# Scores of a second attention in 64x64 array tiles, its keys and queries stored without zero blocks

### What is the reference?

```python
# x: (16, 56, 256), ctx: (16, 1500, 64); everything float32
# 1. attention, 16 heads of 128
q, k, v = (einsum('bsd,hed->bhse', x, W) for W in (W_Q, W_K, W_V))
scores = where(causal, -1e9, einsum('bhse,bhme->bhsm', q, k) / sqrt(128))
x = layernorm(x + einsum('bhse,hde->bsd', softmax(scores) @ v, W_O))

# 2. second attention, 16 heads of 16; keys and values come from ctx.
#    The mask is causal, so only the first 56 rows of ctx count.
qh = heads(x @ Wq.T)                                  # (16, 16, 56, 16)
kh, vh = (heads(t) for t in split(ctx @ Wkv_expand.T, 2, axis=-1))
scores = where(tril, einsum('bhqd,bhkd->bhqk', qh, kh) / 4, min)
x = layernorm(x + merge(softmax(scores) @ vh) @ Wout.T)

# 3. mixture of 8 low-rank experts (rank 64), weights from a small hidden layer
alpha = softmax(relu(x @ W1 + b1) @ W2 + b2)
x = layernorm(x + einsum('bsk,bskd->bsd', alpha, U @ (V @ x)))
```

### What was edited?

Scores: before, a pair's 4 score matmuls take 128 rows of `k2` against 120 columns of `q2`; `q2` holds both sequences of a pair with blocks of zeros, so that each row half meets its own sequence and heads. After, `q2` and `k2` hold no such blocks, and 8 matmuls work on 64 rows and 56 columns each, one for every quarter of the array (row half, column half) and group g. The mask is put down by 4 matmuls in such quarters in place of 2 full ones. DVE takes the maximum and the subtraction for both halves in one instruction each. POOL no longer clears `q2`; ACT alone evicts the queries, in one instruction.

Keys: DVE alone spreads them, 4 tensor_scalar instructions of 128x448 for each n in place of 2 of 64x896 on DVE and 2 on POOL.

Context: the low weights `wk_l`, `wv_l` fill 128 rows instead of 64, so `latent_keys` and `latent_values` use 128 rows in both of their matmuls (the second also multiplies the low part of the context with the low weights).

Clearing `v2` on POOL moves from the start of the kernel to the end of the first group.

```diff
-        wk_l = sb("wk_l", [XL, GP, P], F32R)
+        wk_l = sb("wk_l", [P, GP, P], F32R)
-        wv_l = sb("wv_l", [XL, D], F32R)
-        k2 = sb("k2", [P, GP, 2, PAIRS, HG, S])
+        wv_l = sb("wv_l", [P, D], F32R)
+        k2 = sb("k2", [P, GP, NB, HG, S])
-        q2 = flat(v)[:, 0:GP * 2 * PAIRS * ROWS].rearrange("p (g y a n) -> p g y a n", g=GP, y=2, a=PAIRS)
+        q2 = flat(v)[:, 0:GP * N].rearrange("p (g n) -> p g n", g=GP)
...
 # POOL
-            pool.memset(v2[:], 0.0).then_inc(consts, 1)
-            def expand_keys(n):
-                pool.wait_ge(keys_staged, n + 1)
-                g, c = n % GP, n // GP
-                for r in range(2):
-                    pool.tensor_tensor(k2[0:SLOT, g, r, 4 * c:4 * c + 4, :, :],
-                                       key_blocks(n, 0, r), head_blocks(0), ALU.mult).then_inc(k2_pool, 1)
             group(0, first=True)
+            pool.memset(v2[:], 0.0).then_inc(v2_zeroed, 1)
+            pool.wait_ge(v2_zeroed, 1)
             with pool.Fori(1, NG) as g:
...
-            pool.wait_ge(z_ready, 2 * NH)
-            pool.memset(q2, 0.0).then_inc(q2_zeroed, 1)
...
 # ACT, evac_q2
-                for odd in range(1 if n < 2 else 2):
-                    rows = slice(SLOT * odd, SLOT * (odd + 1))
-                    src = b_qk[n % 2][rows, 0:HALF].rearrange("p (a r m) -> p a r m", r=2, m=S)
-                    for r in range(2):
-                        ins = act.copy(q2[rows, g, r ^ odd, 4 * c:4 * c + 4, SLOT * r:SLOT * r + S], src[:, :, r, :])
-                ins.then_inc(q2_act, 1)
+                act.copy(q2[:, g, c * HALF:(c + 1) * HALF], b_qk[n % 2][:, 0:HALF]).then_inc(q2_evac, 1)
...
 # DVE, expand_keys (its evac_q2, 4 instructions in all, is gone)
-                for r in range(2):
-                    dve.tensor_tensor(k2[SLOT:P, g, 1 - r, 4 * c:4 * c + 4, :, :],
-                                      key_blocks(n, 1, r), head_blocks(1), ALU.mult).then_inc(k2_dve, 1)
+                for h in range(HG):
+                    dve.tensor_scalar(k2[:, g, 8 * c:8 * c + 8, h, :],
+                                      staged(n).rearrange("p (b m) -> p b m", m=S), hmask[:, h:h + 1], None,
+                                      ALU.mult).then_inc(keys_spread, 1)
...
 # PE
-                pe.matmul(b_vo[n % 2][:, 0:HALF], wk_l[:, g, :], ctx_hl[0:XL, batches, 0:S],
+                pe.matmul(b_vo[n % 2][:, 0:HALF], wk_l[:, g, :], ctx_hl[:, batches, 0:S],
...
-                    mm = pe.matmul(dst, hi, wv_l[:], start=False, stop=True)
+                    mm = pe.matmul(dst, hl, wv_l[:], start=False, stop=True)
...
 # PE, scores2
-                for half in range(2):
-                    if p > 0:
-                        pe.wait_ge(sub2_done, 2 * p + half - 1)
-                    pe.matmul(b_z[:, half, :].rearrange("p (a m) -> p a m", m=SLOT)[:, :, 0:S], ident_b[:],
-                              mask[:, :, 0:S], start=True, stop=False, skip_group_check=True)
-                    for y in range(2):
-                        dst = b_z[0:ROWS, half, y * D:(y + 1) * D].rearrange("p (h m) -> p h m", m=SLOT)
-                        mm = pe.matmul(dst[:, :, 0:S],
-                                       q2[:, half, y, p, :], k2[:, half, y, p, :, :], start=False, stop=True,
-                                       skip_group_check=True)
-                    mm.then_inc(s2_ready, 1)
+                pe.wait_ge(q2_evac, 2 * (p // 4) + 2)
+                if p > 0:
+                    pe.wait_ge(sub2_done, p)
+                for odd, r in ((odd, r) for odd in range(2) for r in range(2)):
+                    rows = slice(SLOT * odd, SLOT * (odd + 1))
+                    pe.matmul(b_z[SLOT * r:SLOT * (r + 1), odd, :].rearrange("p (a m) -> p a m", m=SLOT)[:, :, 0:S],
+                              ident_b[rows, rows], mask[rows, :, 0:S], start=True, stop=False, skip_group_check=True)
+                for g, odd, r in ((g, odd, r) for g in range(GP) for odd in range(2) for r in range(2)):
+                    rows = slice(SLOT * odd, SLOT * (odd + 1))
+                    b = 2 * p + r
+                    dst = b_z[SLOT * r:SLOT * r + S, odd, g * D:(g + 1) * D].rearrange("p (h m) -> p h m", m=SLOT)
+                    mm = pe.matmul(dst[:, :, 0:S], q2[rows, g, b * S:(b + 1) * S], k2[rows, g, b, :, :],
+                                   start=False, stop=True, skip_group_check=True)
+                    if g == GP - 1 and r == 1:
+                        mm.then_inc(s2_ready, 1)
```

More of the change, by code:

```diff
@@ L151, in build @@
         zeroed, consts, still_zero = sem("zeroed"), sem("consts"), sem("still_zero")
+        v2_zeroed = sem("v2_zeroed")
         x_hi_act, x_hi_dve, x_lo = sem("x_hi_act"), sem("x_hi_dve"), sem("x_lo")
@@ L163, in build @@
         ctx_hi, ctx_lo = sem("ctx_hi"), sem("ctx_lo")
-        keys_ready, keys_staged, k2_dve, k2_pool = (
-            sem("keys_ready"), sem("keys_staged"), sem("k2_dve"), sem("k2_pool"))
+        keys_ready, keys_staged, keys_spread = sem("keys_ready"), sem("keys_staged"), sem("keys_spread")
         values_ready, values_placed = sem("values_ready"), sem("values_placed")
@@ L171, in build @@
         xT_ready, xT_hi, xT_lo = sem("xT_ready"), sem("xT_hi"), sem("xT_lo")
-        q2_zeroed, p2_zeroed = sem("q2_zeroed"), sem("p2_zeroed")
-        q2_ready, q2_act, q2_dve = sem("q2_ready"), sem("q2_act"), sem("q2_dve")
+        p2_zeroed = sem("p2_zeroed")
+        q2_ready, q2_evac = sem("q2_ready"), sem("q2_evac")
         s2_ready, max2_done, sub2_done, exp2_done, sum2_done, recip2_done = (
@@ L209, in staged @@
             return flat(xraw)[:, n * HALF:(n + 1) * HALF]
[L211 to L218, removed]
         def value_bank(n):
@@ L363, in group @@
                             split_lo(O_, half(O_, h), g * 2 + h + 1)
[L364 to L367, removed]
+                    if not first:
                         norm(s)
             group(0, first=True)
+            pool.memset(v2[:], 0.0).then_inc(v2_zeroed, 1)
+            pool.wait_ge(v2_zeroed, 1)
             with pool.Fori(1, NG) as g:
@@ L470, in place_values @@
                 act.wait_ge(values_ready, n + 1)
+                act.wait_ge(v2_zeroed, 1)
                 b = 2 * n
@@ L573, in _ @@
             place_values(4)
-            act.wait_ge(q2_zeroed, 1)
             evac_q2(0)
@@ L617, in exp2 @@
             def exp2(p):
-                act.wait_ge(sub2_done, 2 * p + 2)
+                act.wait_ge(sub2_done, p + 1)
                 act.activation(p2[p % 3][0:ROWS, :, 0:S], p2[p % 3][0:ROWS, :, 0:S], ACT.Exp,
@@ L764, in group @@
                                 (ctx_hl, ctx_hl, ctx_raw, slice(XL, 2 * XL)),
-                                (wk_l, wk_h, wk_raw, slice(0, XL)), (wv_l, wv_h, wv_raw, slice(0, XL)))):
+                                (wk_l, wk_h, wk_raw, slice(0, P)), (wv_l, wv_h, wv_raw, slice(0, P)))):
                             dve.wait_ge(ctx_hi, n + 1)
@@ L813, in evac_xT @@
                                   dst[0][:, :, cols].bitcast(F32), ALU.subtract).then_inc(xT_lo, 1)
[L815 to L822, removed]
             def first_norm(j):
@@ L838, in _ @@
             first_norm(3)
-            dve.wait_ge(q2_zeroed, 1)
-            evac_q2(0)
             normalize(0, 3)
-            evac_q2(1)
             evac_xT(2, x1)
@@ L899, in recip2, with max2, sub2 @@
                 dve.reciprocal(rinv2[0:ROWS, p % 2, :], rs2[0:ROWS, p % 2, :]).then_inc(recip2_done, 1)
[L901 to L911, removed]
+            scores_of = b_z[0:ROWS, :, :].rearrange("p a (h m) -> p (a h) m", m=SLOT)[:, :, 0:S]
+            def max2(p):
+                dve.wait_ge(s2_ready, 2 * p + 2)
+                dve.tensor_reduce(mx2[0:ROWS, p % 2, :], scores_of, AX_X, ALU.max).then_inc(max2_done, 1)
+            def sub2(p):
                 if p >= 3:
                     dve.wait_ge(t2_ready, p - 2)
-                dve.wait_ge(max2_done, 2 * p + half + 1)
-                dve.tensor_tensor(p2[p % 3][0:ROWS, heads, 0:S], half_scores(half),
-                                  mx2[0:ROWS, p % 2, heads].unsqueeze(2).broadcast_to([ROWS, 8, S]),
+                dve.wait_ge(max2_done, p + 1)
+                dve.tensor_tensor(p2[p % 3][0:ROWS, :, 0:S], scores_of,
+                                  mx2[0:ROWS, p % 2, :].unsqueeze(2).broadcast_to([ROWS, XH, S]),
                                   ALU.subtract).then_inc(sub2_done, 1)
@@ L938, in _ @@
                     dve.wait_ge(w_lo[O_], 2 * NG + 2)
[L939 to L942, removed]
+                max2(u)
+                sub2(u)
                 if u >= 3:
@@ L1163, in latent_values @@
                 elif n == 7:
-                    pe.wait_ge(q2_act, 3)
+                    pe.wait_ge(q2_evac, 3)
                 for i in range(2):
                     b = 2 * n + i
-                    hl, hi = (ctx_hl[0:k, b:b + 2, :].rearrange("p b m -> p (b m)")[:, 0:ROWS] for k in (P, XL))
```

(28 more changed lines are left out.)

### What did one profiled run look like?

One profiled execution on the slowest core, in us unless ns is written; L12 is line 12 of the kernel. 1 busy time (PEld: TensorE's weight loads), 2 busy tenths in 40 slices (PEclk: granted clock), 3 DMA queues, 4 the chain that ended last, 5 costly groups with the idle time before them and its releaser, 6 DMA issues.

```text
span 320.5 us, 7967 instructions
## 1 busy us (share of the span) xinstructions
PE 303.9 (95%) x3297; PEld 256.1 (80%) x3297; DVE 158.0 (49%) x318; ACT 157.7 (49%) x329; POOL 115.8 (36%) x127
## 2 busy tenths in 40 slices
PE   6999988799999999999999999999999899999993
PEld 2677867578988887998888898888887788787782
DVE  3860699830224440113333022442888899565565
ACT  3484654542057754036764205773456657525351
POOL 8210399980026630014641002666342444301111
PEclk9999999999999999999999999999999999999998
DMA  6971000034000160000043000011000000000011
GB/s 217 259 238 71 2 3 2 1 92 173 2 2 2 31 235 0 2 0 2 2 127 139 0 2 2 2 28 42 0 0 2 0 3 2 2 2 0 0 58 58
DMA packets 8927, 14.47 MB, mean 45 GB/s; under 512 B 3008, under 2 KB 6592, under 8 KB 8896
## 3 DMA queue, kind: packets, MB, share of 16 engines
q1 hardware_dynamic: 8896, 14.00, 13.8%
HBM read 13.08 MB, written 0.92 MB: 44 GB/s over the span
## 4 chain that ended last, share of the span: by engine, by line
PE 73%; DVE 13%; ACT 4%; issue 4%; POOL 3%; DMA 1%; POOLq 0%; SPq 0%; ACTq 0%; DVEq 0%
PE b_vo L995 29%; PE b_qk L995 20%; PE b_z L1065 4%; PE b_st L1050 4%; DVE k L748 3%; PE b_z L995 3%; PE b_st L995 2%; PE b_z L1247 2%; PE b_st L1031 2%; POOL w_l L335 2%; DMA xraw<-xT 1%; PE b_st L1260 1%; PE b_vo L1315 1%; DVE raw L915 1%; DVE rs L894 1%
## 5 line engine op out<-in xcount | busy, mean ns | idle before, releaser
L335 POOL TENSOR_TENSOR w_l<-raw,w_h 128x256 fp32r<-128x256 f32 (+1 forms) x50 | 50.3, 1012 | 89.7 <-ACT w_h L428 89.7
L995 PE MATMUL b_qk<-xt_h,w_h 128*128 128x448 f32 x128 | 48.9, 382 | 1.3 <-ACT qT L443 1.3
L995 PE MATMUL b_qk<-xt_h,w_l 128*128 128x448 f32 x128 | 46.9, 366 | 0.0
L995 PE MATMUL b_qk<-xt_l,w_h 128*128 128x448 f32 x128 | 46.9, 366 | 0.0
L710 DVE TENSOR_REDUCE mx<-b_st 120x8 f32<-120x448 f32 x16 | 10.0, 624 | 60.4 <-PE b_st L1050 60.4
L443 ACT COPY qT<-b_qk 128x448 f32<-128x448 f32 x32 | 17.2, 537 | 40.2 <-PE b_qk L995 38.4
L735 DVE TENSOR_TENSOR acc<-b_vo,acc 128x512 f32<-128x512 f32 (+1 forms) x16 | 10.0, 624 | 51.9 <-PE b_vo L995 51.9
L995 PE MATMUL b_vo<-w_h,z_h 128*128 128x256 f32 x112 | 31.8, 284 | 0.3 <-POOL w_l L335 0.3
L328 POOL TENSOR_TENSOR probn<-prob,rinv 120x448 f32<-120x448 f32 x16 | 15.9, 996 | 43.0 <-DVE rinv L722 43.0
L995 PE MATMUL b_vo<-w_l,z_h 128*128 128x256 f32 x112 | 31.3, 280 | 0.0
L995 PE MATMUL b_vo<-w_h,z_l 128*128 128x256 f32 x112 | 31.3, 280 | 0.0
(11 more groups left out here) (168 smaller groups left out, 683.7 us busy)
## 6 DMA issues: line engine op xcount, KB each, us to landing
raw<-weights SPq DMA_DIRECT2D x18, 512.0 KB, 4.2
xraw<-xT SPq DMA_DIRECT2D x2, 448.0 KB, 4.5
acc<-x SPq DMA_DIRECT2D x1, 896.0 KB, 5.8
raw<-weights SPq DMA_DIRECT2D x2, 384.0 KB, 6.9
out<-acc SPq DMA_DIRECT2D x3, 256.0 KB, 2.2
ctx_raw<-ctxT SPq DMA_DIRECT2D x2, 238.0 KB, 7.7
raw<-weights SPq DMA_DIRECT2D x2, 128.0 KB, 3.3
av<-wk SPq DMA_DIRECT2D x1, 128.0 KB, 6.6
```

Of the source, the lines that this page charges most:

```text
L335: pool.tensor_tensor(cols(w_l), cols(raw), cols(w_h).bitcast(F32), ALU.subtract).then_inc(w_lo[m], 1)
L995: last = pe.matmul(out_, a, b, start=(start and n == 0), stop=(stop and n == len(steps) - 1), **kw)
```

### How long did it take before?

| what | value |
|---|---|
| median of 3 runs | 322.57 us (322.16 to 322.73) |
| the profiled execution | 322.2 us, span 320.5 us |
| PE / weight loads / DVE / ACT / POOL busy | 95% / 80% / 49% / 49% / 36% |
| mean granted TensorE clock | 0.997 |
| chain that ended last | PE 73%, DVE 13%, ACT 4%, issue 4%, POOL 3% |
| DVE waits for the scores from PE, 236 to 272 us | 3.6 us, 9 times |
| starts of the 128x256 projection matmuls into `b_vo` | 0.12 us apart |
| clearing of `v2` on POOL (L321) | 6.71 to 10.23 us |
| DVE evicting queries (L821), at 234.14 and 235.32 us | 0.70 us each time |

### Faster or slower?

Run time went down by 2.5%.

| | before | after |
|---|---|---|
| time | 322.38 us median of 4 (322.16 to 322.73) | 314.4 us median of 4 (313.28 to 315.39) |
| ratio | | 0.9749, 95% interval 0.9714 to 0.9784 |
| the profiled execution | 322.2 us, span 320.5 us | 315.39 us, span 313.2 us |
| PE / weight loads / DVE / ACT / POOL busy | 95% / 80% / 49% / 49% / 36% | 93% / 79% / 49% / 50% / 30% |
| mean granted clock | 0.997 | 0.994 |

The account below looks back on a forecast made before the run. Three stretches were taken to bound the time: first group, PE work at 217 to 236 us with DVE's norm close behind, and the pair loop's ring. Gains 0.9 + 4 + 2.9 + 2.4 = 10.2 us gave 312.4 us, range 308.5 to 316.5.

Parts of the forecast that it names:

- The start: Start of the kernel: the v2 clearing on POOL no longer overlaps a DVE cast (2.51 us, twin 0.39); 0.9 us gained.
- The first group: 0 to 65 us, heads 2 and 3: most of PE's 4 us idle goes, context matmuls get cheaper; 4 us gained.
- behind the group: The v2 clearing on POOL, moved after the first group, stops overlapping the early DVE cast; counted as 0.9 us.
- POOL is free: First group: with four tensor_scalar on DVE at about 2.2 us per n, POOL is relieved and PE's idle mostly goes.
- The context matmuls and the layer norm: 217 to 236 us: five calls of four matmuls lose about 0.75 us each to row changes; 2.9 us gained.
- the query evictions leaving DVE: 217 to 236 us: query evictions leave DVE, named beside the norm's chain within the 2.9 us; no size of its own.
- The pair loop: 236 to 272 us, ring through DVE, POOL and PE: scores and masks take 1.0 us instead of 1.9; 2.4 us gained.
- the 3.75 us that were feared without an overlap: Pair loop, rival: quarters do not overlap, scores take 3.0 + 0.75 us, time about 328 us; chance of slower 0.03.
- DVE's 3.6 us of waiting for scores: Pair loop: DVE's waits for scores, 3.6 us in sum, mostly go; behind the 2.4 us taken.

### Why was the prediction right, and where it missed?

The forecast was 312.4 us, in a range from 308.5 to 316.5, and 314.4 us was measured (322.38 before): the way and the range were right, the gain was 8.0 us instead of 10.2. The main causes of the gain are that the spreading of the keys left POOL and that the context matmuls keep one row shape; the main loss is that the moved clearing of `v2` met the last key instructions. Each stands on an experiment that changed one part. With the keys spread by DVE and POOL together again the kernel took 317.2 us (2.8 us lost). With the low context weights in 64 rows again it took 317.86 us (3.5 us lost). With the clearing held back a little it took 311.21 us (3.2 us gained). The parts need not add exactly, since a delay at one place hides another.

The two traces give a second account, by how far the kernel after is ahead at the same piece of work. The forecast's four terms were 0.9, 4, 2.9 and 2.4 us; the traces give 0.91 for the start, 2.81 for the first group (a lead of 3.72 us late in the first attention, less the 0.91), 2.28 for the context matmuls and the norm and 1.18 for the pair loop, 7.2 us together.

**The start, taken as 0.9 us: right.** With the clearing of `v2` gone from 6.7 to 10.2 us, the DVE cast beside it took 0.39 us instead of 2.51, and PE reached the first values 0.91 us earlier (13.61 against 14.52 us). The Trainium skill, "SBUF — State Buffer", in its part on which operations take the port pair that VectorE and GpSimd share, says that a cast, a copy or a tensor_scalar in a two-port mode and a GpSimd instruction block each other for the whole instruction. The trace agrees: the cast was held while the clearing ran and ended 0.25 us behind it (10.48 against 10.23 us).

**The first group, taken as 4 us: 2.81 us by the traces, and two errors that partly cancel.** The forecast put the clearing "behind the group" and left it at that. This step failed. The program has it behind the group on POOL, but POOL reached it at 55.46 us, while DVE was still spreading the last keys. One key instruction lasted 4.92 us (54.30 to 59.22; the shortest takes 0.44), DVE came late to head 4, ACT late to the values, and PE stood for 2.22 us. In the traced execution the granted clock then fell to 0.50 between 65 and 67 us, with matmuls 0.43 us apart instead of 0.23. At the maximum of head 4 the kernel was 4.76 us ahead (59.49 against 64.25 us), afterwards 3.72 us. Holding the clearing back until the maximum of head 4 was done took 311.21 us instead of 314.4, so the meeting cost 3.2 us; without it the change would have gained 11.2 us (322.4 to 311.2), more than was forecast.

The other error is the size. Without the meeting the kernel was 7.58 us ahead at head 4, which is about 6.7 us more than at the start, and not 4, and spreading the keys by DVE alone was worth 6.0 us (311.21 us with the late clearing, against 317.2 us with both engines spreading, where the clearing met nothing either). That the lead at head 4 came out near the forecast in spite of the meeting was luck. The price of the instructions was too low too: four key instructions were to take about 2.2 us and took 4.06 us beside POOL's splits of the weights, since "POOL is free" did not hold (it was busy for 7.82 of 10 us from 45 to 55 us). PE was full there all the same, where it had been busy for 8.26 of 10 us. With the keys on both engines the chain of work ran through POOL for 72% of the time from 46 to 62 us, so it was POOL's queue that had to become shorter. A part of this term is the context matmuls of the keys: with the low weights in 64 rows head 3 came 1.3 us later.

The clearing lies beside tensor_scalar instructions, which that same part of the Trainium skill names among those that can be blocked. The trace agrees that such an instruction is held and not slowed: those of 1.47, 1.46 and 0.92 us beside splits of 1.54, 1.43 and 0.88 us, and the one of 4.92 us beside a split and the clearing, all ended 0.25 us or so behind POOL's instruction. Why the clearing came ahead of the waiting key instruction is open.

**The context matmuls and the layer norm, taken as 2.9 us: the cause right, the size 0.6 us too large.** The forecast put the distance of 0.31 us between these matmuls down to the change between 128 and 64 rows. They now start 0.12 us apart. With the low weights in 64 rows but grouped, so that the shape changed once in a group of four, two 64-row matmuls took as long as two 128-row ones, and each change cost 0.17 to 0.19 us. The Trainium skill, "TensorEngine Tiling (Array Packing)", under its key properties of tiling modes, says: "Changing tiling mode (not just tile) drains the TensorE"; the 0.17 to 0.19 us that each change adds agree. From a late head's `pv` to the first mask of the pair loop the lead grew by 2.28 us (3.72 to 6.00). Of these, 1.75 us went again when the low weights were put back in 64 rows; the rest, where the forecast had the query evictions leaving DVE, was not tested by itself. The five groups of four matmuls ahead of the pair loop took 5.9 us of PE's time before and take 2.5 us now, 3.4 us less (3.7 forecast), but PE then waited for the norm: 0.26 us for ACT's normalized rows and 0.55 us for DVE's low part of the transposed input among others.

**The pair loop, taken as 2.4 us: the scores' price right, its worth wrong.** Masks and scores of a pair took 1.15 us instead of 1.9 (1.0 forecast), so the quarters do overlap; the 3.75 us that were feared without an overlap did not come. Yet the loop gained only 1.18 us (33.31 to 32.13 us from the first mask to the end of the last subtraction). The step that failed is that DVE's 3.6 us of waiting for scores would mostly go: 2.1 us of it stayed. The old loop made the scores in halves: DVE could begin after the first half, 0.95 us after the transposes ended, and PE made the second half meanwhile. The new loop hands over everything at once after 1.15 us. By the traces, most of what was saved on PE had been hidden already. In the chain of work the path from one reciprocal over POOL (1.70 us), the transposes (1.04 us) and the scores to the maximum of the next pair but one takes 4.03 us (246.47 to 250.50) where it took 3.84 (253.80 to 257.64) before, when the first half of the scores was enough (DVE's first maximum begins at 257.64). The chain before, then the chain after:

```profile
253.88 1.70 POOL raw L403
...
255.62 1.03 PE b_st L1260 x8
256.66 0.19 PE b_z L1243
256.85 0.76 PE b_z L1247 x4
257.61 0.19 PE b_z L1243
```

```profile
246.55 1.70 POOL raw L382
...
248.29 1.04 PE b_st L1219 x8
249.33 0.31 PE b_z L1200 x4
249.64 0.84 PE b_z L1206 x16
...
250.50 1.10 DVE mx L868
```

And where nothing is waited for, a pair keeps DVE busy for about 3.9 us (3.6 before), with the score matmuls out of sight. The steady pairs shrank only from 4.06 to 3.93 us (from 249.59 to 261.77 us before and 242.60 to 254.38 after, three pairs each). The rest came from the second and third pair (4.32 and 4.56 us before, 3.67 and 3.86 after), where ACT's eviction of the queries had been on the path. The first pair even grew from 3.32 to 3.58 us, because PE has to wait for the whole subtraction (0.72 us idle in the trace). That DVE's instructions are no longer halved is not the reason: with them halved again, on top of the late clearing, it was 30.60 instead of 30.80 us from the first maximum to the last subtraction. A run in which PE makes the quarters' scores in two halves again was not made, so the split between handover and DVE's own work is read from the traces and not shown by an experiment.

### What carries over to other kernels?

A piece of setup work moved off one collision lands in another unless its new start is tied to an event: look up when its engine will really get there, and what the engine that it can hold up does then; here one wait on a semaphore was worth 3.2 us, 40% of what the whole change had brought. In a ring of engines a step that is made in two halves delays the next engine by its first half only (read here from the traces, not tested), so price a faster version of it by when the first result is handed over, and not by the busy time that it saves. Where matmuls are as short as these (256 columns), keep the number of weight rows the same from one to the next, even at the price of rows that add nothing needed; where that cannot be, group those of one shape. And a lead that comes out as forecast can be two errors that cancel: compare it again when one of them is removed.

### What did the runs show of the hardware?

- Changing between weights of 128 and 64 rows adds 0.17 to 0.19 us at each change for 256 columns (alternating, each step is 0.31 instead of 0.12 us; in pairs of one shape, two steps take 0.41 to 0.43 instead of 0.24). Pairs with 64 and with 128 rows take the same.
- Eight plain float32 matmuls of 224 columns in the four quarters of the array take 0.95 us, and 1.01 us where the two of a quarter follow each other in the program. The order hardly matters, which was not expected.
- A DVE tensor_scalar of 128x448 takes 0.44 us at its shortest. Beside a POOL instruction it ended about 0.25 us behind it (1.47 us beside a split of 1.54), and the one that began beside a split with the clearing of 3.51 us next in POOL's queue lasted 4.92 us, until behind both. A cast of 0.39 us lasted 2.51 us in the same way.
- After an idle time of PE of 2.22 us the granted clock was 0.69 and then 0.50 in the two next stretches of 2 us. In the run with the low weights in 64 rows PE stood for 2.13 us at the same place and the clock stayed at 1.00, so such an idle time does not bring the fall every time. The four executions of the changed kernel go from 313.28 to 315.39 us, the traced one being the longest.
